# Self-attention of a perceiver layer: another PSUM bank for the output product, another order of VectorE's, ScalarE's and TensorE's work, and value blocks filled by two engines

**Profiler page.** One profiled execution on the slowest core, in us unless ns is written; L12 is line 12 of the kernel. 1 busy time (PEld: TensorE's weight loads), 2 busy tenths in 40 slices (PEclk: granted clock), 3 DMA queues, 4 the chain that ended last, 5 costly groups with the idle time before them and its releaser, 6 DMA issues.

```text
span 482.7 us, 18884 instructions
## 1 busy us (share of the span) xinstructions
PE 435.6 (90%) x7202; PEld 340.9 (71%) x7202; DVE 360.8 (75%) x1489; ACT 225.5 (47%) x645; POOL 226.8 (47%) x401
## 2 busy tenths in 40 slices
PE   6999999999999999987887766667699999999996
PEld 6888999888888888864544444445367677777775
DVE  6777777767777667765465677776489999999994
ACT  1123444445444445544676766666244444444442
POOL 5656666655555565545433334433033333333331
PEclk8899999999999999997589999998599999999999
DMA  4786333344445675521446523200000000000000
GB/s 141 241 229 201 99 96 96 96 124 131 130 137 154 182 207 180 149 69 50 134 143 157 168 70 98 60 3 3 1 7 16 18 17 18 19 17 18 17 19 22
DMA packets 50409, 45.09 MB, mean 93 GB/s; under 512 B 3792, under 2 KB 42384, under 8 KB 50192
## 3 DMA queue, kind: packets, MB, share of 16 engines
q1 hardware_dynamic: 49920, 43.79, 31.5%
q10 hardware_dynamic: 400, 0.10, 0.1%
HBM read 31.19 MB, written 10.58 MB: 87 GB/s over the span
## 4 chain that ended last, share of the span: by engine, by line
PE 86%; issue 5%; DVE 5%; ACT 3%; POOL 1%; DMA 0%; ACTq 0%; DVEq 0%; POOLq 0%
PE psum L1066 8%; PE psum L867 7%; PE psum L937 6%; PE psum L868 6%; PE psum L1055 6%; PE psum L1056 6%; PE psum L968 4%; PE psum L998 4%; PE psum L1013 3%; PE psum L1044 3%; PE psum L1026 3%; PE psum L1052 3%; PE psum L933 3%; PE psum L989 3%; PE psum L948 3%
## 5 line engine op out<-in xcount | busy, mean ns | idle before, releaser
L461 POOL TENSOR_TENSOR arena<-arena 128x512 f32<-128x512 f32 x32 | 33.6, 1049 | 66.7 <-DVE arena L762 66.7
L476 POOL TENSOR_TENSOR arena<-arena,half 128x1 f32<-128x1 f32 x32 | 17.5, 548 | 86.0 <-DVE arena L831 86.0
L867 PE MATMUL psum<-arena 128*128 128x129 f32 x256 | 53.1, 289 | 0.0
L868 PE MATMUL psum<-arena 128*128 128x129 f32 x256 | 49.5, 274 | 0.0
L718 DVE SCALAR_TENSOR_TENSOR arena<-row_sb,arena,psum 128x128 f32<-128x128 f32 x128 | 36.8, 382 | 16.8 <-PE psum L937 16.7
L499 ACT ACTIVATE pos_st<-psum 128x512 f32<-128x512 f32 x32 | 19.1, 597 | 55.4 <-PE psum L968 55.1
L1066 PE MATMUL psum<-w_sb,arena 128*128 128x128 f32 x320 | 41.2, 275 | 1.7 <-ACT arena L577 1.7
L427 POOL TENSOR_TENSOR arena<-arena,half 128x1 f32<-128x1 f32 x32 | 17.5, 548 | 51.8 <-DVE arena L677 51.8
L867 PEld LDWEIGHTS psum<-arena 128*128 128x128 f32 x256 | 40.4, 198 | 0.9
L1066 PEld LDWEIGHTS psum<-w_sb,arena 128*128 128x128 f32 x320 | 38.4, 192 | 3.3 <-ACT arena L577 2.2
L868 PEld LDWEIGHTS psum<-arena 128*128 128x128 f32 x256 | 38.9, 192 | 0.0
(11 more groups left out here) (150 smaller groups left out, 1256.4 us busy)
## 6 DMA issues: line engine op xcount, KB each, us to landing
arena<-in_ctx_main SPq DMA_DIRECT2D x32, 512.0 KB
pos_scratch<-pos_st SPq DMA_DIRECT2D x32, 256.0 KB, 3.1
pos_sb<-pos_scratch SPq DMA_DIRECT2D x64, 128.0 KB, 2.9
k_blk<-k_all SPq DMA_DIRECT2D x64, 32.0 KB
out_x<-x_all SPq DMA_DIRECT2D x32, 64.0 KB, 1.5
pos_sb<-in_mask SPq DMA_DIRECT2D x1, 1028.0 KB, 5.3
arena<-piece_scratch SPq DMA_DIRECT2D x64, 9.1 KB
w_sb<-in_weights SPq DMA_DIRECT2D x1, 964.0 KB, 6.2
```

Source lines behind the costliest of these rows:

```text
L461: pool.tensor_tensor(z_sb[:, slot, :].rearrange("p (h j) -> p h j", h=HEADS), sc[:, slot, :].rearrange("p (h j) -> p h j", h=HEADS), mx[:, ...
L867: mm(o, c_sb[:, slot, b, 0, 0:D], c_sb[:, slot, b, 0, :], start=True, stop=False)
L868: mm(o, c_sb[:, slot, b, 1, 0:D], c_sb[:, slot, b, 1, :], start=False, stop=False)
```

**Starting point.**

| | before |
|---|---|
| kernel time, median of 3 runs | 479.78 us (478.8 to 489.8) |
| time of the profiled execution | 484.49 us |
| span in the profile | 482.7 us |
| TensorE (PE) matmuls busy | 435.6 us, 90% |
| VectorE (DVE) busy | 360.8 us, 75% |
| ScalarE (ACT) busy | 225.5 us, 47% |
| Pool busy | 226.8 us, 47% |
| 273 to 336 us, attention alone: PE, DVE, ACT, Pool busy | 43.66, 45.34, 40.77, 25.35 us of 63 |

**Computes.**

```python
# 16 heads of 8 features, 32 tokens, 128 batches
content_score = jnp.einsum('bthd,bshd->bhts', q + u_bias, k)
pos_score = _rel_shift(jnp.einsum('bthd,phd->bhtp', q + v_bias, p))
score = (content_score + pos_score) / math.sqrt(dh)
attn = jax.nn.softmax(score, axis=-1)
ctx = jnp.einsum('bhts,bshd->bthd', attn, v).reshape(b, t, d)
return ctx @ Wout.T + bout        # the caller adds x
```

**Change tried.**

`a_ps_t` moves to bank 5, beside `cnt_ps_t`. VectorE normalises (`cn`) directly after the reciprocal, ahead of the score addition. The waits change with the bank: the context sum no longer waits for the residual addition (`x_att`), the product waits for ScalarE's copy of this step's `cnt_ps_t`, and the transpose into `cnt_ps_t` waits for the last residual addition. ScalarE copies `cnt` before `et`, TensorE transposes `cn` before `e_sb`. Value blocks: Pool fills blocks 0 and 1 behind its subtraction, ScalarE 2 and 3, VectorE none.

```diff
--- before.py
+++ after.py
@@ -211,7 +211,7 @@
         both = psum[:, 6 * 512:8 * 512].rearrange("p (f n) -> p f n", f=2)
         pos_ps_t, et_ps_t = both[:, :, 0:2 * P], both[:, :, 2 * P:4 * P]
         s_ps_t = psum[:, 0:HG * 512].rearrange("p (g n) -> p g n", g=HG)[:, :, 0:P]
-        o_ps_t, a_ps_t, cnt_ps_t = ymc_bank[:, 0:HG * OW], ymc_bank[:, 2 * P:3 * P], xt_ps_t
+        o_ps_t, a_ps_t, cnt_ps_t = ymc_bank[:, 0:HG * OW], xnt_ps_t, xt_ps_t
 
 
         weights_in, rows_in, late_weights_in = sem("weights_in"), sem("rows_in"), sem("late_weights_in")
@@ -240,8 +240,8 @@
         pos_stored = [sem(f"pos_stored{r}") for r in range(PR)]
         pos_in = [sem(f"pos_in{n}") for n in range(UPG)]
         keys_in = [sem(f"keys_in{n}") for n in range(GROUPS)]
-        vblk_pool, vblk_act, vblk_dve, xb_done, s_ps, sc_done, mx_done, z_done, e_done = (
-            sem(n) for n in ("vblk_pool", "vblk_act", "vblk_dve", "xb_done", "s_ps", "sc_done", "mx_done", "z_done", "e_done"))
+        vblk_pool, vblk_act, xb_done, s_ps, sc_done, mx_done, z_done, e_done = (
+            sem(n) for n in ("vblk_pool", "vblk_act", "xb_done", "s_ps", "sc_done", "mx_done", "z_done", "e_done"))
         et_ps, et_done, o_ps, rden_done, cn_done, cnt_ps, cnt_done, a_ps, x_att = (
             sem(n) for n in ("et_ps", "et_done", "o_ps", "rden_done", "cn_done", "cnt_ps", "cnt_done", "a_ps", "x_att"))
         st3_done, mv3_done, ve3_done, rs3_done, x3_done = (sem(n) for n in ("st3_done", "mv3_done", "ve3_done", "rs3_done", "x3_done"))
@@ -311,9 +311,7 @@
             out, val = v_blk[r, slot, :, :, HD * h:HD * h + HD], v_all[r, t]
             if eng is nc.scalar:
                 return eng.activation(out, val, ACT.Copy)
-            if eng is nc.gpsimd:
-                return eng.tensor_copy(out, val)
-            return eng.tensor_reduce(out, val.unsqueeze(4), AX, ALU.add)
+            return eng.tensor_copy(out, val)
 
         block = ctx.enter_context(nc.Block())
 
@@ -467,6 +465,10 @@
                         pool.wait_ge(o_ps, i - 3)
                     pool.wait_ge(v_done, i - 1)
                     spread_values(pool, 0, i - 2, slot).then_inc(vblk_pool, 1)
+                    pool.wait_ge(z_done, cap(i + 1))
+                    pool.wait_ge(vblk_pool, 2 * (i - 2) + 1)
+                    spread_values(pool, 1, i - 2, slot).then_inc(vblk_pool, 1)
+                    pool.wait_ge(vblk_pool, 2 * (i - 2) + 2)
 
             merged(cross, 7, attend, MERGE + 2, 2)
 
@@ -545,19 +547,19 @@
                     act.wait_ge(v_done, i - 1)
                     if is_step(i, 2):
                         act.wait_ge(zeros_set, KB + 3)
-                    for h in range(1, HG - 1):
+                    for h in range(2, HG):
                         last = spread_values(act, h, i - 2, slot)
                     last.then_inc(vblk_act, 1)
-                if on(2):
-                    act.wait_ge(et_ps, i - 1)
-                    if on(4):
-                        act.wait_ge(o_ps, i - 3)
-                    act.activation(et[:, slot, :, :].rearrange("p (f h) n -> p f (h n)", f=2), et_ps_t, ACT.Copy).then_inc(et_done, 1)
                 if on(5):
                     act.wait_ge(cnt_ps, i - 4)
                     if on(7):
                         act.wait_ge(a_ps, i - 6)
                     act.activation(cnt[:, other, :], cnt_ps_t, ACT.Copy).then_inc(cnt_done, 1)
+                if on(2):
+                    act.wait_ge(et_ps, i - 1)
+                    if on(4):
+                        act.wait_ge(o_ps, i - 3)
+                    act.activation(et[:, slot, :, :].rearrange("p (f h) n -> p f (h n)", f=2), et_ps_t, ACT.Copy).then_inc(et_done, 1)
                 if on(1):
                     act.wait_ge(z_done, i)
                     if on(3):
@@ -737,6 +739,13 @@
                 if on(4):
                     dve.wait_ge(o_ps, i - 3)
                     dve.reciprocal(rden[:, slot, :, :], o_ps_t.rearrange("p (g n) -> p g n", g=HG)[:, :, 32:OW]).then_inc(rden_done, 1)
+                if on(4):
+                    dve.wait_ge(rden_done, i - 3)
+                    if on(6):
+                        dve.wait_ge(cnt_ps, i - 5)
+                    dve.tensor_tensor(cn[:, slot, :].rearrange("p (g h n) -> p g h n", g=HG, h=HG),
+                                      o_ps_t.rearrange("p (g n) -> p g n", g=HG)[:, :, 0:32].rearrange("p g (h n) -> p g h n", h=HG),
+                                      rden[:, slot, :, :].unsqueeze(3).broadcast_to([P, HG, HG, HD]), ALU.mult).then_inc(cn_done, 1)
                 if on(0):
                     dve.wait_ge(s_ps, i + 1)
                     u = i // UT
@@ -746,13 +755,6 @@
                         dve.wait_ge(z_done, i - 1)
                     dve.tensor_tensor(sc[:, slot, :].rearrange("p (g n) -> p g n", g=HG), s_ps_t,
                                       pos_sb[:, u % UPG, i % UT, :].rearrange("p (g n) -> p g n", g=HG), ALU.add).then_inc(sc_done, 1)
-                if on(4):
-                    dve.wait_ge(rden_done, i - 3)
-                    if on(6):
-                        dve.wait_ge(cnt_ps, i - 5)
-                    dve.tensor_tensor(cn[:, slot, :].rearrange("p (g h n) -> p g h n", g=HG, h=HG),
-                                      o_ps_t.rearrange("p (g n) -> p g n", g=HG)[:, :, 0:32].rearrange("p g (h n) -> p g h n", h=HG),
-                                      rden[:, slot, :, :].unsqueeze(3).broadcast_to([P, HG, HG, HD]), ALU.mult).then_inc(cn_done, 1)
                 if on(6):
                     dve.wait_ge(a_ps, i - 5)
                     dve.wait_ge(xb_done, i - 5)
@@ -760,13 +762,6 @@
                 if on(0):
                     dve.wait_ge(sc_done, i + 1)
                     dve.tensor_reduce(mx[:, slot, :], heads(sc[:, slot, :]), AX, ALU.max).then_inc(mx_done, 1)
-                if on(2):
-                    if is_step(i, 2):
-                        dve.wait_ge(zeros_set, KB + 3)
-                    if on(4):
-                        dve.wait_ge(o_ps, i - 3)
-                    spread_values(dve, HG - 1, i - 2, slot).then_inc(vblk_dve, 1)
-
             merged(cross, 9, attend, MERGE + 2, 6)
 
             def feed(i, slot, on):
@@ -989,6 +984,16 @@
                             last = mm(s_ps_t[S * b:S * b + S, h, :].rearrange("p (h j) -> p h j", h=HG), qu_all[r, j, S * b:S * b + S],
                                       k_blk[r, g % KB, :, P * k + S * b:P * k + S * b + S], start=True, stop=True)
                     last.then_inc(s_ps, 1)
+                if on(5):
+                    if on(6):
+                        pe.wait_ge(cnt_done, j - 5)
+                    else:
+                        pe.wait_ge(k_done, TILES)
+                        pe.wait_ge(q_done, TILES)
+                    pe.wait_ge(cn_done, j - 4)
+                    if on(7):
+                        pe.wait_ge(x_att, j - 6)
+                    nc.tensor.transpose(cnt_ps_t, cn[:, other, :], ident).then_inc(cnt_ps, 1)
                 if on(2):
                     pe.wait_ge(e_done, j - 1)
                     if on(3):
@@ -997,30 +1002,18 @@
                     for g in range(HG):
                         last = nc.tensor.transpose(et_ps_t[:, g // 2, (g % 2) * P:(g % 2) * P + P], e_sb[:, slot, g * P:(g + 1) * P], ident)
                     last.then_inc(et_ps, 1)
-                if on(5):
-                    if on(6):
-                        pe.wait_ge(cnt_done, j - 5)
-                    else:
-                        pe.wait_ge(k_done, TILES)
-                        pe.wait_ge(q_done, TILES)
-                    pe.wait_ge(cn_done, j - 4)
-                    nc.tensor.transpose(cnt_ps_t, cn[:, other, :], ident).then_inc(cnt_ps, 1)
                 if on(6):
-                    pe.wait_ge(cnt_done, j - 5)
-                    pe.wait_ge(cn_done, min(j - 3, TILES))
+                    pe.wait_ge(cnt_done, min(j - 4, TILES))
                     if on(7):
                         pe.wait_ge(x_att, j - 6)
                     mm(a_ps_t, cnt[:, slot, :], W("awo"), start=True, stop=True).then_inc(a_ps, 1)
                 if on(3):
                     pe.wait_ge(et_done, j - 2)
-                    pe.wait_ge(vblk_pool, j - 2)
+                    pe.wait_ge(vblk_pool, 2 * (j - 2))
                     pe.wait_ge(vblk_act, j - 2)
-                    pe.wait_ge(vblk_dve, j - 2)
                     pe.wait_ge(v_done, min(j + MERGE - 4, TILES))
                     if on(4):
                         pe.wait_ge(cn_done, j - 3)
-                    if on(6):
-                        pe.wait_ge(x_att, j - 5)
                     for g in range(HG):
                         for b in range(BT):
                             last = mm(o_ps_t[S * b:S * b + S, g * OW:(g + 1) * OW], et[:, other, g, S * b:S * b + S],
```

(7 more changed lines are left out.)

**Forecast.** The prediction took a ring through VectorE and TensorE, 3.01 us a step, as the bound; 11 us from 22 steps plus 3 us from the ten before made 14 us less, likeliest 466 us, range 459 to 475 us.

**Outcome.** Faster: a run takes 2.4% less time than it did.

The kernel after takes 469.53 us (median of 5 runs, 469.05 to 471.76) against 479.78 us; the ratio is 0.9762, 95% interval 0.9728 to 0.9796. That is 11.4 us less by the ratio, 10.3 us by the medians.

The account below looks back on a forecast made before the run.

Parts of the forecast that it names:

- The normalisation goes first, so TensorE's turn runs under the score addition: VectorE's self-attention step: of 0.88 us from normalisation to residual addition only the normalisation's own 0.28 stays, 0.60 us less.
- The value block leaves VectorE, 0.28 us less a step.: VectorE's self-attention step: its own value block goes, 0.28 us less, leaving a floor of 2.13 us a step.
- A ring over Pool, closed over two steps, about 2.35 us a step.: Pool's subtraction and two value blocks, 1.8 us from maximum to context sum, then 2.9 us to the next maximum.
- 2.5 us a step, 22 steps, 11 us.: Context sum's 22 steps after 275 us: 2.5 us each allowing for jitter and order, 0.5 us saved each, 11 us.
- The steps beside the cross attention, 0.3 us each.: Ten earlier steps sharing the engines with the positions' products: about 0.3 us saved each, 3 us.
- The way to a slower kernel: Pool ring closed within one step instead of two: step 4.7 us, 1.7 more, kernel about 530 us; chance of slower 0.04.

**Why the prediction was right, and where a step of it missed.**

The prediction was 466 us with a range of 459 to 475; measured were 469.53 us, ratio 0.9762. The direction came out, and the time lies in the range, but the saving was 11.2 us between the traces at equal clock where 14 were forecast, and one of the two terms by which VectorE's step was to shrink was wrong.

**The main cause.** In the kernel before, the context sum and the output product lay in one PSUM bank, and the waits that keep an engine's write apart from another's read in that bank closed a ring: the product waited for VectorE's normalisation, which reads the context sum and came behind the score addition, and the context sum waited for VectorE's residual addition, which reads the product. One turn took 3.01 us. The bank with TensorE's and ScalarE's order, without any other part of the change, gave 467.95 us (ratio 0.9712), and that order of the two engines without the bank gave 482.07 us (ratio 0.9996, before at 481.6): so it is the bank that does it; whether it would with the old order of the two engines was not run. Without the bank, moving VectorE's normalisation up opened the first of the two waits and gave 471.86 us (ratio 0.9805). The Trainium skill says in "PSUM — Partial Sum Buffer", section "PSUM bank collisions raise a hardware error", that engines must not touch the same bank in the same partition quadrants at once, and that the compiler's back end adds a dependency between two such instructions whatever their addresses. In this kernel the waits are written out in its code. The traces here agree that the price of a shared bank is paid in such dependencies: with the order of TensorE and ScalarE changed and the bank kept, the product started 0.11 us behind the end of the normalisation of a different tile, whose data it does not use. No run here let a collision happen.

**"The normalisation goes first, so TensorE's turn runs under the score addition" (0.60 us).** Right, and it holds without the bank. With only VectorE's normalisation moved up, the regular step went from 3.01 to 2.41 us, by just those 0.60, and the kernel took 471.86 us (ratio 0.9805, 0.9747 to 0.9863). What still held that step was the other wait for the shared bank, the context sum's for the residual addition: the same work of VectorE in the same order took 2.32 us where the bank was split. The bank and VectorE's order are two ways to open the same ring, not two gains to be added: with the bank split, but VectorE's order and the value blocks as before, the time was 467.95 us (ratio 0.9712).

**"The value block leaves VectorE, 0.28 us less a step."** Wrong. With only the value blocks moved, the kernel took 482.44 us against 481.6 (ratio 1.0024, 0.9993 to 1.0055). The prediction read the step as one ring through VectorE's list of work and took 0.28 us off it. A second ring of the same 3.01 us ran through TensorE (context sum, scores, score addition, normalisation, product, residual addition) and did not contain the block; VectorE waited 0.30 us for the scores instead. In the kernel after the move gains nothing either: with the old value blocks back it took 468.63 us (ratio 0.9717).

**"A ring over Pool, closed over two steps, about 2.35 us a step."** Right in kind. In the trace after, Pool's subtraction starts at 300.36 and 302.86 us, and its two blocks end at 302.04, 0.10 us before the context sum; two steps took 4.87 us (2.37 and 2.50), 2.43 us a step. From the end of the maximum (300.23) to the context sum (302.14) it was 1.91 us where 1.8 were forecast, and from there to the end of the next maximum (305.09) 2.95 where 2.9 were. With Pool's second block left out (a quarter of the values missing) the mean step fell from 2.67 to 2.57 us and the kernel took 468.17 us; of the 0.41 us freed in two steps half did not come through, because the product then waited 0.24 us for ScalarE's copy. So the value blocks, meant to relieve VectorE, now hold the step, by some 0.1 us.

**"2.5 us a step, 22 steps, 11 us."** Too much, and here lies the difference of about 3 us to the forecast. The last steps of the 22 only drain the pipeline, and they gave nothing: 11.04 us with the old step of 3.01 us and 10.96 us after, both at a granted clock of 0.95. The mean of the 18 steps before them went from 3.11 to 2.67 us, 0.44 us saved instead of 0.5, or 7.8 us in all. The trace shows two parts of that mean. Between the undisturbed steps (3.01 and 2.43 us) lie 0.57 us, 10.3 us over 18 steps; 2.5 us of that is gone in single long steps, which cost 1.8 us more than the regular step in the trace before and 4.3 us after. Some of them have a gap within one group of matmuls that no semaphore explains (timeline of TensorE in after):

```profile
307.41 0.48 PE L984 MATMUL psum<-k_blk,qu_all 32*32 32x128 f32 x26
308.51 0.41 PE L984 MATMUL psum<-k_blk,qu_all 32*32 32x128 f32 x6 [0.62 <-issue]
```

L984 stops after 26 of its 32 matmuls for 0.62 us, and this step of VectorE takes 3.21 us. That such stops cost less in the slower kernel can be seen where two kernels give TensorE the same list, the kernel before (the first pair of lines) and the one with only VectorE's normalisation moved up (the second pair):

```profile
311.23 0.44 PE L998 MATMUL psum<-w_sb,arena 128*128 128x128 f32 x2 [0.41 <-issue]
322.32 0.27 PE L1026 MATMUL psum<-v_blk,arena 128*32 128x36 f32 x6 [0.32 <-issue]
```

```profile
302.50 0.44 PE L998 MATMUL psum<-w_sb,arena 128*128 128x128 f32 x2 [0.69 <-issue]
312.75 0.27 PE L1026 MATMUL psum<-v_blk,arena 128*32 128x36 f32 x6 [0.87 <-issue]
```

These are the same two places of the same two steps. In the kernel before, the first stop cost nothing (the step took 3.01 us) and the second 0.54 us; in the other kernel the stops were longer, and the steps took 3.21 and 3.38 us, 0.80 and 0.97 more than its 2.41. In the kernel before a step had 0.47 us of idle TensorE ahead of the product and as much ahead of the context sum, in which part of a stop can vanish. That this idle time is the reason is argued and not shown; no run took the stops away.

**"The steps beside the cross attention, 0.3 us each."** They gave a little more: from the first to the 8th residual addition 26.05 us before, 22.77 after, 3.3 us in seven steps or 0.47 us a step; the regular ones went from 3.61 to 3.19 us. The last six steps looked as if they had given 2.2 us more, but that is the clock: a kernel with the old step of 3.01 us drained in the same 11.0 us when the granted clock was 0.95 instead of 0.59.

**The way to a slower kernel**, the Pool ring closed within a single step, did not come about: the context sum of a step takes the blocks that Pool filled in the step before.

**What to carry to other kernels.**

Look for waits whose only reason is a shared bank: the instruction that waits does not read what the other makes. Two such waits in opposite directions close a ring whose length is the sum of what lies between. Splitting the bank, with the new order of TensorE and ScalarE, took both away (ratio 0.9712); the order on one engine opened one of them and gave most of it (0.9805); both together gave no more than the bank (0.9717). Before moving work off an engine, follow the rings of the step that do not pass through that work: if one of them is as long, the engine only gets idle time, and the engine that receives the work may become the next to end a wait.

**What the runs showed that I had not expected.**

Two rings of equal length, 3.01 us, lay over each other, and the timeline of the regular step showed VectorE without idle time ahead of the score addition, as if it bound the step alone; only the run with its block moved (idle 0.30 us there, step still 3.01) brought out the other.

The same trap stood in the kernel with only the normalisation moved up: VectorE's records leave no gap, and yet its step of 2.41 us was 0.09 us longer than its own work needed in the split bank (2.32).

TensorE stops in the middle of a group of matmuls with no semaphore behind it: 0.62 us at 308.51 and 1.62 us at 277.01 us in the kernel after, 0.69 us at 302.50 in the one with VectorE's order alone. The stops do not fall at random. Kernels that give TensorE the same list stop at the same places of it, though at other times: behind the second of four transposes and behind the 26th matmul of a context sum in the pair above. Counted in the traces from 272 to 330 us, each stop lies 121 to 125 matmuls, or a multiple of that, behind the one before; not every such place shows a stop. So they belong to a place in the list of instructions and not to a wait in the kernel. What happens at these places stays open.
